# Two moves in a transformer layer: the bias-table rows ahead of the modulation, the weight unpacking into the statistics loop

## The edit

The preparation of the 16 rows moves ahead of modulation groups 1 and 2. A row is now copied to 128 partitions by a DMA that reads the DRAM row with a partition stride of zero, instead of a load, a TensorE product with ones and a VectorE copy. Four buffers take the place of one, and the heads alternate between the DMA queues of SyncE and ScalarE. In stage 3 the unpacking of chunk t // 2 follows the statistics of every odd tile t, instead of following tile t in the quantisation loop, and a maximum over one column goes from GpSimd to VectorE.

```diff
-            srep = sb1("srep", [128, 384], BF16)
+            srep4 = sb1("srep4", [128, 4, 384], BF16)
...
+            for h in range(NH):
+                sl = h % 4
+                qe = "sync" if h % 2 == 0 else "scalar"
+                src5 = AP(dtaus, 384 * h, [[0, 128], [1, 384]])
+                sq.add(qe, lambda e, src5=src5, sl=sl: e.dma_start(
+                    out=srep4[:, sl, :], in_=src5),
+                    reads=["dtaus"], writes=[f"srep:{sl}"], dma=True)
+                sq.add(qe, lambda e, h=h, sl=sl: e.dma_start(
+                    out=dtau[:, 384 * h:384 * (h + 1)], in_=srep4[:, sl, :]),
+                    reads=[f"srep:{sl}"], writes=[f"dtau:{h}"], dma=True)
+
             mod_group(1)
             mod_group(2)
-
-            for h in range(NH):
-                sq.add("sync", lambda e, h=h: e.dma_start(
-                    out=srowb[:, 0:384], in_=dtaus[h:h + 1, :]),
-                    reads=["dtaus"], writes=["srowb"], dma=True)
-                sq.add("tensor", lambda e: e.matmul(
-                    p_gen[:, 0:384], ones1[:], srowb[:, 0:384], start=True, stop=True),
-                    reads=["srowb", "ones1"], writes=["p_gen"])
-                sq.add("vector", lambda e: e.tensor_copy(srep[:], p_gen[:, 0:384]),
-                       reads=["p_gen"], writes=["srep"])
-                sq.add("sync", lambda e, h=h: e.dma_start(
-                    out=dtau[:, 384 * h:384 * (h + 1)], in_=srep[:]),
-                    reads=["srep"], writes=[f"dtau:{h}"], dma=True)
...
             for t in range(NT):
                 ln_stats(t)
+                if t % 2 == 1:
+                    unpack_chunk(t // 2)
             ln_batch()
...
-                sq.add("gpsimd", lambda e, b=b: e.tensor_scalar_max(
+                sq.add("vector", lambda e, b=b: e.tensor_scalar_max(
                     stmp1[:, b:b + 1], stmp1[:, b:b + 1], 1e-5),
                     reads=[f"t1:{b}"], writes=[f"t1:{b}"])
...
-                if t < NCH:
-                    unpack_chunk(t)
```

## The computation

```python
mod = (_silu(c) @ wmod).reshape(8, 6, 1, -1)
sa, ca, ga, sb, cb, gb = (mod[:, i] for i in range(6))
ga = (2 * (ga >= 0) - 1) * jnp.maximum(jnp.abs(ga), 0.25)      # gb likewise
h = _layernorm(x) * (1 + ca) + sa
x = x + ga * attention(h)          # softmax(q k^T + rel_emb[bucket] * scale, causal) v, Wo
h = _layernorm(x) * (1 + cb) + sb
# second half, on h:
enc = (packed_weight[None, :] >> shifts[:, None] & 3).reshape(-1)
w = (enc.astype(jnp.float32) - 1.0).reshape(1024, 1024) * weight_scale
act_scale = 127.0 / jnp.maximum(jnp.max(jnp.abs(h), -1, keepdims=True), 1e-05)
x = x + gb * (jnp.clip(jnp.round(h * act_scale), -128, 127) / act_scale @ w.T + bias)
```

## Baseline

| what | value |
|---|---|
| time, median of 2 runs (lowest, highest) | 1361.06 us (1351.14, 1370.98) |
| the profiled execution, its own time | 1354.3 us |
| its span, slowest core (core 5) | 1352.8 us |
| TensorE busy | 768.3 us (57% of the span) |
| VectorE busy | 548.4 us (41%) |
| ScalarE busy | 428.0 us (32%) |
| GpSimd busy | 142.3 us (11%) |
| stage 1, up to the first attention product | 0 to 339.1 us |
| stage 2, up to the first statistics of stage 3 | 339.1 to 1055.4 us |
| stage 3 | 1055.4 to 1352.8 us |
| one tile of the quantisation loop, tiles 0 to 7 | 14.5 us |
| the same, tiles 8 to 15 | 11.0 us |
| a load `srowb<-dtaus` in the chain of waits, up to 285 us | 2.2 to 3.2 us |
| the same, after 288 us | 1.3 to 1.5 us |

### Its profile

The page is one execution under the profiler, slowest core; times in us unless marked ns, Lnnn a source line. Parts: engine busy times, 40 slices in busy tenths (PEclk is TensorE's granted clock), DMA queues, the critical chain, the costliest instruction groups (busy, mean ns, idle before and its releaser), DMA issues.

```text
span 1352.8 us, 16605 instructions; the slowest of 8 cores (1339.6 to 1352.8 us)
## 1 busy us (share of the span) xinstructions
PE 768.3 (57%) x3869; PEld 314.9 (23%) x3869; DVE 548.4 (41%) x1308; ACT 428.0 (32%) x849; POOL 142.3 (11%) x254
## 2 busy tenths in 40 slices
PE   0304424210989787887978788797599200101198
PEld 0001200000434333333433333342133000000043
DVE  0066500013333334243333424324256856664467
ACT  0003200100174654635465463646500122223300
POOL 0122211100111111212111110000000011110000
PEclk9999999555889788888978888897799655555589
DMA  9611146530210111111021110000000000000023
GB/s 293 205 16 15 16 134 243 165 57 13 38 12 9 29 11 28 14 24 14 7 29 11 26 14 14 6 1 17 17 1 0 28 5 0 0 0 1 0 97 152
DMA packets 45654, 59.58 MB, mean 44 GB/s; under 512 B 33149, under 2 KB 36301, under 8 KB 42488
## 3 DMA queue, kind: packets, MB, share of 16 engines
q0 software_dynamic: 32352, 33.59, 11.6%
q1 hardware_dynamic: 13134, 24.87, 5.7%
q10 hardware_dynamic: 74, 0.06, 0.0%
HBM read 56.74 MB, written 10.14 MB: 49 GB/s over the span
## 4 chain that ended last, share of the span: by engine, by line
PE 49%; DMA 18%; DVE 16%; issue 9%; ACT 5%; DVEq 1%; SPq 1%; POOL 0%; ACTq 0%; POOLq 0%
PE p_o L723 15%; PE p_s L615 8%; PE p_s L684 6%; DMA swm<-wm 5%; PE p_v L643 5%; PE p_s L786 4%; PE p_f L932 4%; DMA swq<-wq 2%; DMA sx<-x 2%; DMA swk<-wk 2%; DMA swv<-wv 2%; DMA srowb<-dtaus 2%; DVE sh L879 2%; DVE soT L593 2%; ACT sPt L699 2%
## 5 line engine op out<-in xcount | busy, mean ns | idle before, releaser
L699 ACT ACTIVATE sPt<-p_s 128x512 bf16<-128x512 f32 (+3 forms) x640 | 297.0, 535 | 247.5 <-PE p_s L684 245.4
L723 PE MATMUL p_o<-sPt,sv 128*65 128x512 bf16 (+3 forms) x640 | 228.3, 406 | 96.4 <-DVE soT L757 36.1
L911 PE MATMUL p_tr<-sid,sy 128*128 128x128 bf16 x128 | 25.1, 271 | 194.9 <-DVE sy L906 175.8
L654 DVE CAST sv<-p_v 128x128 bf16<-128x128 f32 x128 | 37.7, 295 | 237.2 <-PE p_v L649 226.5
L684 PE MATMUL p_s<-sqt,skt 64*128 64x512 bf16 (+3 forms) x640 | 125.2, 402 | 7.1 <-DVE skt L622 7.1
L723 PEld LDWEIGHTS p_o<-sPt,sv 128*65 128x65 bf16 x640 | 66.0, 116 | 222.4 <-issue 212.4
L394 PE MATMUL p_mod<-swm,scsil 128*1 128x512 f32 x96 | 44.4, 613 | 76.3 <-DMA swm<-wm 76.2
L643 PE MATMUL p_v<-swv,shT 128*128 128x128 bf16 x1024 | 86.3, 232 | 0.0
L643 PEld LDWEIGHTS p_v<-swv,shT 128*128 128x128 bf16 x1024 | 72.7, 104 | 15.4 <-issue 7.9
L707 DVE TENSOR_TENSOR sPt<-sPt,sE 128x240 bf16<-128x240 bf16 (+1 forms) x256 | 61.1, 266 | 37.3 <-ACT sPt L699 32.6
L786 PE MATMUL p_s<-swo,soT 128*128 128x512 bf16 x256 | 62.4, 388 | 15.6 <-DVE soT L593 15.6
(11 more groups left out here) (104 smaller groups left out, 796.3 us busy)
## 6 DMA issues: line engine op xcount, KB each, us to landing
swm<-wm POOLq DMA_DIRECT2D x24, 1024.0 KB, 6.5
sx<-x SPq DMA_DIRECT2D x16, 512.0 KB
out<-sx SPq DMA_DIRECT2D x16, 512.0 KB
srbt<-dsumB SPq DMA_DIRECT2D x16, 256.0 KB
swq<-wq POOLq DMA_DIRECT2D x64, 32.0 KB, 2.1
swk<-wk POOLq DMA_DIRECT2D x64, 32.0 KB, 2.1
swv<-wv POOLq DMA_DIRECT2D x64, 32.0 KB, 2.1
swo<-wo POOLq DMA_DIRECT2D x8, 256.0 KB, 4.1
```

The costliest lines, as they stand in the source:

```text
L654: sq.add("vector", lambda e, t=t, vb=vb, pv=pv: e.tensor_copy(sv4[:, vb, t, :, 0:64], pv[:].rearrange("p (g c) -> p g c", c=64)), reads=[p ...
L699: hb=hb: e.activation(sPt[:, sl, hb, qoff:512], pb[:, qoff:512], AF.Exp, bias=EXPB, scale=F1),
L723: sl=sl, nkt=nkt, vb=vb: e.matmul(p_o2[hb][:, qoff:512], sv[:, vb, kt, 65 * hb:65 * hb + 65], sPt[:, sl, hb, qoff:512], start=(kt == 0), s ...
```

## Timing with the edit

The edit saved 0.87% of the run time.

| | before | after |
|---|---|---|
| time, median (lowest, highest), us | 1353.48 (1346.56, 1383.19), 22 runs | 1340.17 (1334.07, 1380.18), 23 runs |
| ratio, 95% interval | | 0.9913 [0.9892, 0.9934] |
| span of the profiled execution, slowest core | 1352.8 (core 5) | 1336.1 (core 0) |
| stage 1, up to the first attention product | 339.1 | 308.2 |
| stage 2, up to the first statistics of stage 3 | 716.3 | 712.4 |

Ratios leave out executions in which one die ran slower, so they differ a little from the quotient of the medians. The change is worth 0.9%, about 12 us: 31 us gained in stage 1, 18 us lost in stage 3. Stage 2 has the same code; over the eight cores it lasts 708.9 to 716.3 us before (mean 713.0) and 711.5 to 714.7 us after (mean 713.3), so the 4 us between the two slowest cores are not a saving.

What follows compares the result with a forecast made beforehand. It took VectorE's in-order waits as the bound: behind the sixteen rows before the gate row, and for packed weights in stage 3. From 1361 us, 40 gained and 21 lost gave 1342 us, 8 times in 10 between 1322 and 1362.

Steps and rivals of the forecast that it cites:

- The 50 us that VectorE waited behind the sixteen rows before it took the gate row: Stage 1: with the rows moved ahead, VectorE's 50 us wait before the gate row goes; net gain 40 us.
- What the moved rows cost the weight loads: Stage 1: the moved rows carry 3.1 MB beside serial weight loads; half meet the first modulation loads, adding 4 us.
- What the small transfers of the gate code lose beside the output weights' loads: Gate code, end of stage 1: five or six small transfers share DMA engines with output weight loads, costing about 6 us.
- The unpacking taken out of the loop: Quantisation loop, stage 3: all sixteen tiles take 11.0 us, gaining 28 us; the maximum on VectorE saves 2 us.
- The statistics that end later: Stage 3 statistics: eight chunks add 26 us, VectorE stands still 25 us for packed weights; statistics end 51 us later.
- The way to the other side: Stages 1 and 3: GpSimd's multiplies hold up statistics (19 us), moved rows delay weight loads 12 us more; gives 1373 us.

## Looking back

### Why the forecast of 1342 us held, and which of its terms did not

The main cause of the small gain: two effects of opposite sign. The moved bias rows alone measured 1321.5 us against 1354.0 (a gain of 33 us), the moved unpacking alone 1372.4 us (a loss of 18.5 us); together they measured 1340.2 us, a ratio of 0.9913. The loss is made by one wait, in which VectorE stands still for 24.6 us until the last packed weights have landed. With three of the eight chunks loaded early and the order of the work kept, the wait was gone and stage 3 fell from 315.5 to 291.4 us, 6 us below the 297.4 us before the change.

- **The 50 us that VectorE waited behind the sixteen rows before it took the gate row.** Right: it now takes the gate row 0.1 us after ScalarE has made it. But the forecast subtracted 50 - 6 - 4 = 40 us, and the moved rows brought 33.
- **What the moved rows cost the weight loads: the mis-sized term.** The forecast gave 4 us, for the half of the copies that meets the first modulation loads, and put the other half at nothing without a reason. But both halves met small weight loads, which wait for one another, so that what each gets longer adds up: beside the odd heads' copies each took 3.3 us instead of 2.1 (medians), with the DMA engines busy for only 34% of that stretch. The first load of modulation group 1, the second of the three groups, came 14.6 us later on the mean of the cores, 19 us later on core 0 (201.5 instead of 182.5 us). With the odd heads' copies left out the loads of that stretch were back at 2.1 us and the mean delay at 9 us. So the first half cost 9 us where 4 were forecast, and the second 5.6 where nothing was.
- **What the small transfers of the gate code lose beside the output weights' loads.** The forecast gave 6 us; the gate code took 26.6 instead of 24.5 us in the two traces. This error of 4 us hid a part of the one before.
- **The unpacking taken out of the loop.** Forecast 28 + 2 us; measured 264.8 - 233.9 = 30.9 us from the first maximum to the end. A tile takes 10.9 us.
- **The statistics that end later.** Forecast 25 us of standstill and 26 us of unpacking, together 51; measured 24.6 us of standstill in 49.0 us. The sum for stage 3 was a loss of 21 us; 18 came.
- **The way to the other side.** It had two parts, and the forecast used neither: GpSimd's multiplies hold up the statistics for 19 us, and the moved rows delay the weight loads by 12 us more than the 4. The first did not come: the statistics beside a multiply took 0.69 us, as without one. Its price was also high: 19 us are eight whole multiplies, while the addition in the loop had lost 2.42 - 0.69 = 1.7 us to each, 14 us. A hold was real in another order: with all chunks unpacked one behind another, seven conversions beside a multiply took 2.0 us instead of 0.29, 12 us in all, and that kernel measured a ratio of 0.9825 and not the expected 0.973. The second part came: in the two traces ScalarE ended the absolute value of the gate row 17 us later, 13 more than the 4.

That 1342 lies within 2 us of the measured 1340.2 is luck. Two errors of opposite sign (40 for 33 gained, 21 for 18 lost) put the sum of -19 us nearer to the measured -12. And the forecast started from 1361 us, the median of two executions (1351 and 1371 us), while 22 executions have their median at 1353.5; from there the same terms give 1334.5 us, still inside the range. What stays open is how much of the copies' price is their read of one DRAM row by all 128 partitions and how much their store; that was not tried.

### What to carry to other kernels

Before work is moved to an earlier place on an engine that executes in order, read when its data land there: the moved unpacking added some 24 us at its new place and took 31 us out of the loop, and what turned this into a loss was the wait of 24.6 us in front of it. A transfer that is moved under a chain of loads which wait for one another is not free, even when the DMA engines are mostly idle; count the loads that it meets and what each gets longer. And an interleaving may be worth keeping for what it puts side by side: unpacking between the statistics put GpSimd's multiplies beside operations that they don't hold up, unpacking in one piece put them beside conversions that they do.

### What the runs showed of the hardware that was not expected

A GpSimd multiply of two bf16 tiles (2.1 to 2.4 us) holds some VectorE operations until it has ended, and not others. An int32 to bf16 conversion of 128x256 that met it took 2.02 us instead of 0.29; an addition of two bf16 tiles took 2.42 instead of 0.69 in the loop before the change; the statistics of 128x512 f32 took 0.69 us with and without it. The addition in the timeline of the kernel before, without and with a multiply beside it:

```profile
1087.21 0.69 DVE L879 TENSOR_TENSOR sh<-sh,b2t 128x1024 bf16<-128x1024 bf16 x1
...
1100.03 2.42 DVE L879 TENSOR_TENSOR sh<-sh,b2t 128x1024 bf16<-128x1024 bf16 x1
```

The Trainium skill, page "SBUF — State Buffer", section "SBUF: two separate sides", says that VectorE and GpSimd share one pair of ports by an exclusive lock: whichever starts first, a GpSimd operation or one of VectorE that uses both ports or (against a GpSimd operation that reads SBUF) has two inputs in SBUF, gets the pair for the whole instruction, and the other fully blocks. The trace agrees for the addition, which has two inputs: 2.42 us. The conversion (2.02 us) has one input and falls under the rule only if it uses both ports, the statistics (0.69 us) fall outside only if they use one; no run here shows which they use.

With the 16 DMA engines busy for 34% of the stretch from 160 to 194 us (14% before, up to 181 us), a small weight load took 3.3 us instead of 2.1 (medians of the last weight third). A low DMA share did not mean that a load was undisturbed.
